# Reordering the embedding stage of a small language model: angles first, additions behind them, one normalising operation

**Trace summary.** The page is one execution under the profiler, slowest core; times in us unless marked ns, Lnnn a source line. Parts: engine busy times, 40 slices in busy tenths (PEclk is TensorE's granted clock), DMA queues, the critical chain, the costliest instruction groups (busy, mean ns, idle before and its releaser), DMA issues. The chain is left out here.

```text
span 3489.5 us, 61645 instructions
## 1 busy us (share of the span) xinstructions
PE 3194.3 (92%) x20358; PEld 1656.6 (47%) x20366; DVE 2106.6 (60%) x5862; ACT 1214.2 (35%) x2823; POOL 1670.0 (48%) x924
## 2 busy tenths in 40 slices
PE   4678999999999999999999999999999998787997
PEld 2344434444444444444444444444444443365775
DVE  6864444566656665666466646664666467674554
ACT  3763333333324333333333333333333333321111
POOL 5741544355545554555455545553555356553332
PEclk9899999999999999999999999999999999888999
DMA  5865100121211010100110010001010100206996
GB/s 174 307 242 173 49 31 28 34 77 58 73 51 57 16 32 31 41 20 26 39 37 16 23 49 31 20 17 56 16 37 14 58 16 13 79 7 199 259 255 146
DMA packets 123825, 253.64 MB, mean 73 GB/s; under 512 B 38844, under 2 KB 41532, under 8 KB 121072
## 3 DMA queue, kind: packets, MB, share of 16 engines
q1 hardware_dynamic: 79456, 200.37, 17.1%
q0 software_dynamic: 44048, 49.26, 5.5%
HBM read 144.61 MB, written 202.16 MB: 99 GB/s over the span
## 5 line engine op out<-in xcount | busy, mean ns | idle before, releaser
L1170 POOL TENSOR_TENSOR a_first_probs<-a_first_probs,a_probs 128x2048 f32<-128x2048 f32 (+2 forms) x256 | 951.0, 3715 | 802.4 <-ACT a_probs L1250 784.4
L1410 DVE CUSTOM_DVE_ANT_0 a_spread<-a_ps_ring,a_work 128x128 bf16<-128x128 f32 (+1 forms) x1488 | 753.8, 554 | 763.7 <-PE a_ps_ring L1746 759.7
L1250 ACT ACTIVATE a_probs<-a_ps_ring 128x512 f32<-128x512 f32 (+3 forms) x1280 | 507.6, 474 | 367.8 <-PE a_ps_ring L1778 261.8
L1181 POOL DMA_INDIRECT d_slots<-a_rows,a_place_i x349 | 347.8, 997 | 79.6 <-issue 71.8
L1177 POOL TENSOR_TENSOR a_attn_t<-a_attn_t,a_sum_inv 128x512 f32<-128x512 f32 x64 | 81.9, 1280 | 501.2 <-DVE a_sum_inv L1425 501.2
L1768 PE MATMUL a_ps_ring<-a_k_t,a_q_t 32*128 32x512 f32 (+3 forms) x1536 | 219.4, 536 | 52.0 <-DVE a_row_max L1410 37.7
L1768 PE MATMUL a_ps_ring<-a_heads 32*128 32x512 f32 (+3 forms) x1536 | 213.2, 532 | 36.6 <-DVE a_row_max L1410 25.9
L1250 ACT ACTIVATE a_first_probs<-a_ps_ring 128x512 f32<-128x512 f32 x256 | 135.8, 606 | 302.7 <-PE a_ps_ring L1778 277.6
L1730 PEld LDWEIGHTS a_ps_dense<-a_v_w,a_work 128*128 128x128 f32 x1920 | 218.9, 192 | 33.2 <-issue 33.2
L1425 DVE RECIPROCAL a_sum_inv<-a_sum_inv 128x128 f32<-128x128 f32 x256 | 229.6, 928 | 4.3 <-ACT a_sum_inv L1269 4.3
L1734 PE MATMUL a_ps_dense<-a_work,a_k_w 128*128 128x512 f32 x480 | 222.0, 605 | 9.1 <-ACT a_spread L1285 9.1
(11 more groups left out here) (323 smaller groups left out, 5048.9 us busy)
## 6 DMA issues: line engine op xcount, KB each, us to landing
d_normed_t<-e_normed_t SPq DMA_DIRECT2D x7, 2048.0 KB, 12.7
a_work<-d_normed_t SPq DMA_DIRECT2D x7, 2048.0 KB, 7.9
a_hidden<-d_hidden SPq DMA_DIRECT2D x56, 256.0 KB, 2.7
out<-a_hidden SPq DMA_DIRECT2D x56, 256.0 KB, 2.0
d_slots<-a_rows SPq DMA_DIRECT2D x32, 408.8 KB, 5.3
x_rows<-d_slots SPq DMA_DIRECT2D x32, 408.8 KB, 5.6
d_hidden<-e_hidden SPq DMA_DIRECT2D x5, 2048.0 KB
x_w_gate<-w_gate SPq DMA_DIRECT2D x16, 512.0 KB, 6.3
```

Source lines behind the costliest of these rows:

```text
L1170: nc.gpsimd.tensor_tensor(total_of, total_of, probs_of(m)[:, :, 0:width], ALU.add).then_inc(added, 1)
L1181: nc.gpsimd.indirect_dma_start(slot_rows, bass.IndirectOffsetOnAxis(ap=place_i[:, j, choice:choice + 1], axis=0), rows[:, j, :], None, bou ...
L1250: nc.scalar.activation(probs_of(m)[:, h, 0:width], score_bank(m, h)[:, 0:width], ACT.Exp).then_inc(exp_done, 1)
L1410: nc.vector.tensor_tensor_reduce(unused[:, (HG * k + h) % N_UNUSED, 0:width], row_bank(k, h)[:, 0:width], decay[:, at:at + width], 1.0, NE ...
```

**Old kernel.**

- median of three runs: 3479.42 us
- the profiled execution: 3491.25 us, span 3489.5 us
- a batch of the embedding, from the wave product at 155.26 to that at 182.56: 27.30 us
- in the whole span: PE, DVE, ACT, POOL busy: 92%, 60%, 35%, 48%
- from 163 to 200 us: PE, DVE, ACT, POOL busy, of 37 us: 24.64, 30.04, 28.47, 24.70 us

**Task.**

```python
def _L0_tok_ref(token_ids, frequencies, phases, amplitudes, W_proj, b_proj, token_bias):
    ...                                   # (8, 1024) tokens
    theta = 2.0 * jnp.pi * freq * t[None, :, None] + phase
    sin_c = amp * jnp.sin(theta)
    cos_c = amp * jnp.cos(theta)
    wave_repr = jnp.concatenate([sin_c, cos_c], axis=-1)
    embedded = jnp.einsum('btf,df->btd', wave_repr, W_proj) + b_proj
    return embedded + token_bias[token_ids]

h = _L0_tok_ref(x, ...)
h = h + _L0_attn_ref(_layernorm(h, axis=-1), ...)
h = h + _L0_ffn_ref(_layernorm(h, axis=-1), ...)
return h
```

**Change tried.** GpSimd first issues all eight gathers of a batch, then makes its additions: the first three once the next batch's angles are done, the rest once its waves are. VectorE starts the next batch's angles before the first tile, reduces them after that tile, bounds them after the next, and makes the waves a tile sooner; ScalarE takes the sines and TensorE turns the waves a tile sooner. Normalising is one operation with a scale and a bias, for which VectorE multiplies minus the mean by the reciprocal deviation. The value bias' product comes before the first waves. One lead projection of the attention (and each after it) is issued a place sooner.

```diff
--- before.py
+++ after.py
@@ -190,9 +190,11 @@
 PI_3 = TWO_PI - PI_1 - PI_2
 PI_BELOW = 3.1415925
 LEAD_AT = {(7, 1): ((0, 0, 4),), (7, 3): ((1, 0, 4),), (7, 7): ((2, 0, 4),), (8, 0): ((3, 0, 4),), (8, 1): ((4, 0, 2),),
-           (8, 2): ((4, 2, 4),), (8, 3): ((5, 0, 2),), (8, 4): ((5, 2, 4),), (8, 5): ((6, 0, 2),), (8, 6): ((6, 2, 4),)}
+           (8, 2): ((4, 2, 4),), (8, 3): ((5, 0, 2),), (8, 4): ((5, 2, 4),), (8, 5): ((6, 0, 2),),
+           (8, 6): ((6, 2, 4),), (8, 7): ((7, 0, 4),)}
 LEAD_TAKEN_AT = {(7, 5): (0, 2), (8, 0): (2, 3), (8, 1): (3, 4), (8, 3): (4, 5), (8, 5): (5, 6), (8, 7): (6, 7)}
 LEAD_TAKEN_LATE = 7
+ADDED_BEFORE_WAVES = 3
 MAXIMA_TURNED_BEFORE = 9
 
 
@@ -264,8 +266,8 @@
             sem(n) for n in ("wave_ps_full", "waves_t_done", "hid_ps_full", "hidden_done"))
         stats_done, moments_done, variance_done, deviation_done, rstd_done = (
             sem(n) for n in ("stats_done", "moments_done", "variance_done", "deviation_done", "rstd_done"))
-        centred, normed_done, tr_ps_full, normed_t_done, residual_done = (
-            sem(n) for n in ("centred", "normed_done", "tr_ps_full", "normed_t_done", "residual_done"))
+        shift_done, normed_done, tr_ps_full, normed_t_done, residual_done = (
+            sem(n) for n in ("shift_done", "normed_done", "tr_ps_full", "normed_t_done", "residual_done"))
         hidden_out = [sem(f"hidden_out{k}") for k in range(3)]
         normed_out = [sem(f"normed_out{p}") for p in range(2)]
 
@@ -330,7 +332,7 @@
                     bass.IndirectOffsetOnAxis(ap=index[:, b * NT + t:b * NT + t + 1], axis=0)).then_inc(rows_in[b % 3], 16)
 
             def add_output_bias(b, t):
-                pool.wait_ge(centred, NT * b + t + 1)
+                pool.wait_ge(normed_done, NT * b + t + 1)
                 nc.gpsimd.tensor_tensor(hidden[b % 3][:, t, :], hidden[b % 3][:, t, :], b_out[:],
                                         ALU.add).then_inc(residual_done, 1)
 
@@ -348,10 +350,15 @@
                     pool.wait_ge(b_out_done, 1)
                 if 1 <= b < NB - 2:
                     pool.wait_ge(hidden_done, NT * b)
-                for t in range(NT):
-                    if b + 2 < NB:
+                if b + 2 < NB:
+                    for t in range(NT):
                         gather(b + 2, t)
-                    if b > 0:
+                if b > 0:
+                    for t in range(NT):
+                        if b + 1 < NB and t == 0:
+                            pool.wait_ge(angles_done, b + 2)
+                        if b + 1 < NB and t == ADDED_BEFORE_WAVES:
+                            pool.wait_ge(waves_done, b + 2)
                         add_output_bias(b - 1, t)
 
         @block.vector
@@ -438,7 +445,7 @@
 
             def spread_moments(b):
                 dve.wait_ge(moments_done, NT * (b + 1))
-                wait_from_1(dve, centred, NT * (b - 1))
+                wait_from_1(dve, normed_done, NT * (b - 1))
                 wait_from_1(dve, rstd_done, b - 1)
                 nc.vector.tensor_copy(deviation[b % 2][:], moments[b % 2][:, :, 1]).then_inc(variance_done, 1)
                 nc.vector.tensor_scalar(minus_mean[b % 2][:], moments[b % 2][:, :, 0], -1.0, None, ALU.mult).then_inc(variance_done, 1)
@@ -447,6 +454,10 @@
                 dve.wait_ge(deviation_done, b + 1)
                 wait_from_1(dve, normed_done, NT * (b - 1))
                 nc.vector.reciprocal(rstd[b % 2][:], deviation[b % 2][:]).then_inc(rstd_done, 1)
+                dve.wait_ge(rstd_done, b + 1)
+                dve.wait_ge(variance_done, 2 * (b + 1))
+                nc.vector.tensor_tensor(minus_mean[b % 2][:], minus_mean[b % 2][:], rstd[b % 2][:],
+                                        ALU.mult).then_inc(shift_done, 1)
 
             def make_masks():
                 dve.wait_ge(masks_in, 16 * 3)
@@ -479,13 +490,15 @@
                 nc.vector.tensor_tensor(cols, row_max[:, tiles, :, 0], row_max[:, tiles, :, 1], ALU.max).then_inc(max_done, 1)
 
             split_bias()
+            spread_v_b()
             start_angles(0)
             reduce_angles(0)
             bound_angles(0)
             make_waves(0)
-            spread_v_b()
             finish_output_bias()
             for b in range(NB):
+                if b + 1 < NB:
+                    start_angles(b + 1)
                 for t in range(NT):
                     take_hidden(b, t)
                     if t > 0:
@@ -495,13 +508,11 @@
                     if t == 1 and b > 0:
                         invert_deviation(b - 1)
                     if b + 1 < NB:
+                        if t == 0:
+                            reduce_angles(b + 1)
                         if t == 1:
-                            start_angles(b + 1)
-                        if t == 2:
-                            reduce_angles(b + 1)
-                        if t == 3:
                             bound_angles(b + 1)
-                        if t == 5:
+                        if t == 4:
                             make_waves(b + 1)
                 take_stats(b, NT - 1)
                 take_moments(b, NT - 2)
@@ -536,16 +547,12 @@
                 act.wait_ge(variance_done, 2 * b + 1)
                 nc.scalar.activation(deviation[b % 2][:], deviation[b % 2][:], ACT.Sqrt, bias=eps[:]).then_inc(deviation_done, 1)
 
-            def centre(b, t):
-                act.wait_ge(variance_done, 2 * (b + 1))
+            def normalise(b, t):
+                act.wait_ge(rstd_done, b + 1)
+                act.wait_ge(shift_done, b + 1)
                 wait_from_1(act, tr_ps_full, NT * b + t - 3)
                 nc.scalar.activation(normed[:, t % 4, :], hidden[b % 3][:, t, :], ACT.Identity,
-                                     bias=minus_mean[b % 2][:, t:t + 1]).then_inc(centred, 1)
-
-            def scale(b, t):
-                act.wait_ge(centred, NT * b + t + 1)
-                act.wait_ge(rstd_done, b + 1)
-                nc.scalar.activation(normed[:, t % 4, :], normed[:, t % 4, :], ACT.Identity,
+                                     bias=minus_mean[b % 2][:, t:t + 1],
                                      scale=rstd[b % 2][:, t:t + 1]).then_inc(normed_done, 1)
 
             def take_turned(b, t):
@@ -590,24 +597,21 @@
                     root(b - 1)
                 for t in range(NT):
                     if b > 0:
-                        centre(b - 1, t)
-                        if t > 0:
-                            scale(b - 1, t - 1)
+                        normalise(b - 1, t)
                         if t > 1:
                             take_turned(b - 1, t - 2)
                     if b + 1 < NB:
-                        if t == 4:
+                        if t == 3:
                             take_sines(b + 1)
                         if t == 6:
                             take_waves(b + 1)
                     for n in range(*LEAD_TAKEN_AT.get((b, t), (0, 0))):
                         take_lead(n)
                 if b > 0:
-                    scale(b - 1, NT - 1)
                     take_turned(b - 1, NT - 2)
                     take_turned(b - 1, NT - 1)
             for n in range(LEAD_TAKEN_LATE, 2 * N_PROJ):
-                if n == MAXIMA_TURNED_BEFORE:
+                if n == MAXIMA_TURNED_BEFORE + 1:
                     take_row_shift()
                 take_lead(n)
 
@@ -697,15 +701,15 @@
             pe.wait_ge(consts_in, 16 * N_CONSTS)
             pe.wait_ge(ones_set, 1)
             pe.wait_ge(bias_split, 1)
+            turn_v_b()
             turn_waves(0)
-            turn_v_b()
             for b in range(NB + 1):
                 for t in range(NT):
                     if b < NB:
                         project(b, t)
                     if b > 0 and t > 0:
                         turn(b - 1, t - 1)
-                    if t == 6 and b + 1 < NB:
+                    if t == 5 and b + 1 < NB:
                         turn_waves(b + 1)
                     if b == NB and t > 0:
                         row_scores(t - 1)
@@ -717,7 +721,8 @@
                 if k == MAXIMA_TURNED_BEFORE:
                     turn_maxima()
                 row_scores(k)
-                lead(k, 0, DC)
+                if k + 1 < N_GROUPS:
+                    lead(k + 1, 0, DC)
```

**Forecast.** The prediction took order, no full engine, to bound the embedding, about the first 300 us of 3479. Seven batches at 3.7 us, 26 us, plus up to 5 at the start gave 31 us: 3449 us, range 3430 to 3470.

**After the run.** The kernel now needs 0.54% less time.

The changed kernel takes 3461.76 us in the median of 14 runs, against 3479.6 us for the kernel before beside it: a ratio of 0.9946, 95% interval 0.9932 to 0.9961, which is 14 to 24 us. The forecast was 3449 us.

A forecast was written before the change was run, and what follows sets the result against it.

The forecast's parts named there:

- The order of the angles: Embedding batches: starting angles before the first tile, additions behind them, removes a 5.9 us stall per batch.
- The stall: Mid batch in the embedding: TensorE idle 5.88 us before the turn while ScalarE waits 4.01 us for angles; should go.
- the second of two reasons for late angles: Embedding: GpSimd's additions hold VectorE up, first rounding 1.67 us against 0.43; the other reason: angles start behind two tiles.
- What the order gives back: Embedding batch: the reciprocal moves behind four angle operations and three reductions, about 2.5 us later.
- The sum: Embedding: net 3.4 us plus some 0.3 from operations no longer held up, 3.7 in each of seven batches, 26 us.
- Late gathers: Embedding, way to no gain: burst gathers land after the next batch's start; time near 3476 us, no separate chance given.
- One normalising operation: Embedding, ScalarE: loses 64 operations, said to be off the path.
- Start and end: Embedding: value bias' matmuls, 5.1 us, move into the wait for gathered rows, up to 5 us; end keeps its length.

**Why the prediction was right in its direction and wrong in its main reason.**

**The main cause.** The gain comes mostly from GpSimd's list: gathers in one burst, additions behind the angles and the waves. Put alone into the kernel before, it took the six middle batches from 161.31 to 140.91 us, brought the attention's start forward by 19.0 us, and gave a ratio of 0.9946, the same as the whole change. It works because the additions no longer hold VectorE up on its way to the angles: the first rounding fell from 1.67 us in the median to 0.43, five operations ahead of the last angle operation took 2.81 us in a batch instead of 7.12, that operation came 3.90 us sooner behind the means, and the batch shrank by 3.4 us. VectorE never waited for gathered rows in a middle batch before, so it isn't that the rows came sooner. Which part of the list does it, the burst or the waits, is open, as they were tried together.

**The order of the angles was the step that failed.** The prediction said that order bounds a batch, and that starting the angles before the first tile, with the additions behind them, removes the 5.88 us in which TensorE stood idle. The stall did go, but the order wasn't needed for it to shrink, and in the middle batches it costs more than it gives: with angles, sines and waves put back at their old places in the changed kernel, the six batches took 137.29 us instead of 146.96. Most of that is lost again at the start and the end, so with the old places the attention started only 2.2 us sooner. With the new order but GpSimd's old list the six batches took 162.02, no less than before, because the angles then waited 3.8 to 4.0 us a batch for gathered rows. The right reading of the stretched operations, 1.67 us for 0.43, was in the prediction, as the second of two reasons for late angles.

**What the order gives back** was seen, but its cost was missed. The reciprocal was to come about 2.5 us later and came 2.40 us later (6.17 against 3.77 us behind the means). That agreement is partly luck: the seven operations that it now stands behind, at 0.43 to 0.69 us each, add up to 3.0 to 4.8 us, and the delay stayed below that as VectorE had stood idle 1.70 us ahead of the reciprocal before the change. TensorE's idle time before the first turn, 2.30 us before, grew by 4.7 us to 7.0, nearly twice the deduction of 2.5, and is TensorE's largest wait in a batch after the change. With the reciprocal moved ahead of the batch's first tile, the six batches took 131.22 us, 15.7 less than in the changed kernel.

**The sum** was 3.7 us in each of seven batches, 26 us. Four middle batches did give 3.3 to 3.6 us each, but the first gave 1.1 and the seventh 0.8, and one was 0.6 us longer: there VectorE waited 4.54 us for rows. That the four came near 3.7 us is partly luck, as 4.7 us were given back and not 2.5. TensorE's idle time in a middle batch fell by 1.9 us, from 9.6 to 7.7; the rest is busy time, 17.7 us before and 16.1 after, and why that fell is open. All seven together gave 15.2 us. Late gathers, the way to no gain that the prediction named, thus came true in one batch of the profiled execution.

**One normalising operation** was called off the path. With the new order it is, in the middle batches: two operations again gave 146.75 us for the six. In the kernel before it isn't: alone it gave 7.7 us there (153.58).

**Start and end.** The value bias' product moved into the wait for the gathered rows, as said; TensorE did it at 13.77 us, and the first batch's means came 6.8 us sooner, where up to 5 were forecast. Not all of that is the product's: with it early but the angles at their old places, the means came only 2.7 us sooner (54.23 against 56.89). The other 4.1 us are the new order's, with which VectorE starts the second batch's angles while it would wait for the first tile. The end was to keep its length and lost 2.65 us, to 59.08; with the angles at their old places it took 62.11, against 61.73 before, and why the order shortens it is open.

**The whole time.** These add up to 24.6 us up to the attention's start, against 31 forecast, and to 17.8 us in the span. The attention took 6.6 us more in the second profiled execution, within the 20.3 us by which its length varied among eight executions with the same attention code. The time lay in the range of 3430 to 3470 us, at 3461.76, but not by the sum that led there.

**What to carry to other kernels.**

Where two engines hold each other up, read the stretched operations first: an operation of 0.43 us with a median of 1.67 says that moving the other engine's work away may give the time back without any new order. When work is moved to the front of a list, price what it now stands before (here a reciprocal of 0.18 us that a whole engine waits for), and when its input comes. A change of several parts is worth taking apart in both directions: a part that is worth nothing beside the others (one operation, 146.96 against 146.75 us) was worth 7.7 us without them.

**What the runs showed of the hardware.**

Whether GpSimd's additions held a VectorE operation up hung on its operands. In the kernel before, the first wave product, of two tensors in SBUF, took 1.33 us where it takes 0.66 to 0.69 undisturbed; the sum of a PSUM tile and a gathered tile never took over 0.69 us. Only three of the 64 sums began while an addition ran, but so did 21 of the 64 statistics operations, which read one tile in SBUF, and none of these took over 0.69 us either. Operations on the tiles of hidden rows and of waves in the kernel before, ns min/median/max:

```profile
L425 DVE TENSOR_TENSOR e_hidden<-e_ps_hid,e_rows x24: 656/690/692, 57.0 to 239.8; 128x512 f32<-128x512 f32 x24
...
L418 DVE TENSOR_TENSOR e_sines<-e_sines,a_spread x2: 1326/1328/1331, 100.6 to 182.6; 128x512 f32<-128x512 f32 x2
```

The Trainium skill, "SBUF — State Buffer", section "Who interferes with whom", states that a VectorE instruction with two SBUF inputs contends with a GpSimd instruction that reads SBUF, and one with at most one SBUF input doesn't, outside the two-port modes. The two rows agree: 0.69 us at most with one input in SBUF, 1.33 us with two. The rounding has one input and was held up too, 1.67 us; that could fall under the exception, but no run here shows its mode.

Not expected was how long the wait can last. In the changed kernel with the reciprocal moved ahead of the first tile, beside three additions back to back, 3.72 us from 124.99 on, a wave product that started at 125.96 took 3.31 us: it waited not for one addition of 1.27 us but to the end of all three, and then did its work. It isn't always so. In the kernel before, amid five additions in a row, an operation of two tensors in SBUF got in between two of them, at 1.66 us instead of 0.69:

```profile
194.62 7.49 POOL L334 TENSOR_TENSOR a_heads<-a_heads,e_b_out 128x512 f32<-128x512 f32 x5 [4.00 <-ACT e_normed L542]
...
196.47 1.66 DVE L395 TENSOR_TENSOR e_theta<-e_theta,e_rows 128x512 f32<-128x512 f32 x1
```

What decides between the two is open. Gathering the additions made collisions rarer here, but one of them could cost 2.65 us.

TensorE's long wait also came with a lower granted clock. In the changed kernel the clock was 0.50, the lower of its two levels (1.2 GHz), from 124.60, within the 7.0 us wait that ended at 129.23, to 134.90, and the four matmuls of the turn behind that wait took 1.11 us. With the reciprocal moved ahead of the first tile the wait was 3.16 us; the same four matmuls took 0.66 us behind it, at a clock of 0.95, and the lower level lasted from 118.8 to 122.2. How much of the 15.7 us between the two kernels is the clock's was not measured.
